# A DLRM tower on eight cores: both layers of a block in one step, gathers of four rows by all fields, block 0 placed by TensorE

**Profile.** The page is one execution under the profiler, slowest core; times in us unless marked ns, Lnnn a source line. Parts: engine busy times, 40 slices in busy tenths (PEclk is TensorE's granted clock), DMA queues, the critical chain, the costliest instruction groups (busy, mean ns, idle before and its releaser), DMA issues.

```text
span 332.9 us, 2683 instructions; the slowest of 8 cores (321.1 to 332.9 us)
## 1 busy us (share of the span) xinstructions
PE 258.5 (78%) x844; PEld 163.3 (49%) x844; DVE 223.3 (67%) x200; ACT 162.9 (49%) x193; POOL 231.3 (69%) x139
## 2 busy tenths in 40 slices
PE   0057534592999889968997899899979897985987
PEld 0023212351657446734674466557636674654555
DVE  0143303933996799679968997899699887949500
ACT  1230204326366636663666377459745964645303
POOL 5787303473599878977898689857957796965800
PEclk9999675598799999999999999899999999996999
DMA  6959949986319964896599469938980997000000
GB/s 164 284 107 235 269 119 243 226 181 146 62 48 244 228 132 140 207 221 116 155 229 218 90 193 224 229 61 233 217 182 4 228 219 186 3 0 1 0 0 0
DMA packets 27584, 50.30 MB, mean 151 GB/s; under 512 B 15633, under 2 KB 20770, under 8 KB 22578
## 3 DMA queue, kind: packets, MB, share of 16 engines
q1 hardware_dynamic: 21858, 46.00, 59.0%
q10 hardware_dynamic: 3664, 3.61, 3.9%
q0 software_dynamic: 2048, 0.53, 1.8%
HBM read 49.34 MB, written 0.79 MB: 151 GB/s over the span
## 4 chain that ended last, share of the span: by engine, by line
DMA 28%; POOL 21%; PE 18%; DVE 16%; issue 11%; ACT 5%; SPq 1%; DVEq 0%; POOLq 0%; ACTq 0%
DMA xrep<-x_rows 18%; POOL z_lo_P L358 12%; POOL emb L347 8%; DVE z_cut L630 6%; PE psum L411 4%; PE psum L422 4%; PE psum L412 4%; DMA x_rows<-emb 3%; DMA emb<-table,index_sb 3%; DMA z<-x_rows 3%; ACT z_hi L544 3%; DVE z_whole L630 3%; DVE psum L630 2%; DVE z_lo_D L638 2%; PE psum L405 2%
## 5 line engine op out<-in xcount | busy, mean ns | idle before, releaser
L358 POOL TENSOR_TENSOR z_lo_P<-z_cut,z_hi 128x1024 fp32r<-128x1024 f32 x70 | 166.6, 2394 | 67.4 <-ACT z_hi L544 67.0
L411 PE MATMUL psum<-z_hi,w_hi 128*128 128x512 f32 x204 | 95.4, 468 | 43.4 <-ACT z_hi L544 43.3
L544 ACT ACTIVATE z_hi<-z_cut 128x1024 fp32r<-128x1024 f32 x70 | 73.6, 1057 | 83.2 <-DVE z_cut L630 80.4
L630 DVE TENSOR_TENSOR z_cut<-xrep,psum 128x1024 f32<-128x1024 f32 x70 | 84.0, 1213 | 18.7 <-DMA xrep<-x_rows 13.1
L412 PE MATMUL psum<-z_hi,w_lo 128*128 128x512 f32 x204 | 84.6, 415 | 0.0
L411 PEld LDWEIGHTS psum<-z_hi,w_hi 128*128 128x128 f32 x204 | 40.7, 200 | 72.2 <-ACT z_hi L544 47.9
L347 POOL DMA_INDIRECT emb<-table,index_sb x64 | 64.2, 1002 | 13.2 <-issue 10.9
L405 PE MATMUL psum<-z_whole,w_full 128*128 128x512 f32 x104 | 52.0, 626 | 4.4 <-DVE z_whole L630 4.4
L412 PEld LDWEIGHTS psum<-z_hi,w_lo 128*128 128x128 f32 x204 | 41.0, 201 | 11.6 <-issue 4.3
L422 PE MATMUL psum<-z_lo_P,w_hi 128*128 128x512 f32 x140 | 46.8, 417 | 0.0
L638 DVE TENSOR_TENSOR z_lo_D<-psum,z_hi 128x1024 fp32r<-128x1024 f32 x32 | 39.0, 1218 | 6.8 <-ACT z_hi L544 6.8
(11 more groups left out here) (36 smaller groups left out, 113.2 us busy)
## 6 DMA issues: line engine op xcount, KB each, us to landing
xrep<-x_rows SPq DMA_DIRECT2D x64, 512.0 KB, 13.3
z<-x_rows SPq DMA_DIRECT2D x7, 1024.0 KB, 7.6
x<-x_rows SPq DMA_DIRECT2D x8, 256.0 KB, 3.2
xrep<-w_cut ACTq DMA_DIRECT2D x1, 1920.0 KB, 12.4
w_full<-w_whole ACTq DMA_DIRECT2D x1, 1024.0 KB, 15.0
emb<-table,index_sb POOLq DMA_INDIRECT x64, 7.6
z<-x_rows SPq DMA_DIRECT2D x4, 256.0 KB, 6.0
x_rows<-emb SPq DMA_DIRECT2D x8, 64.0 KB, 3.7
```

The source lines that it names most:

```text
L358: pool.tensor_tensor(z_lo["P"][:, slot(b, it, "P", LOW_RING["P"]), :, :], z_cut[:, slot(b, it, "P", CUT_RING), :, :], z_hi[:, slot(b, it, ...
L411: pe.matmul(acc, w_hi[:, w, m, :], z_hi[:, z, m, :], start=(first and m == 0), stop=False)
L544: act.activation(z_hi[:, slot(b, it, "DP", HIGH_RING), :, :], z, ACT.Copy).then_inc(hi_ready, 1)
L630: dve.tensor_tensor(z, xrep[:, n % 2, 2 * p:2 * p + 2, :], h.unsqueeze(1).broadcast_to([P, 2, TOK]), ALU.mult).then_inc(z_ready, 1)
```

**Timings so far.**

| what | us |
|---|---|
| time, median of 3 runs (lowest to highest) | 336.4 (334.82 to 336.76) |
| the profiled execution: its own time | 334.66 |
| its span on the slowest core (all cores: 321.1 to 332.9) | 332.9 |
| TensorE busy (844 matmuls) | 258.5 (78%) |
| VectorE busy | 223.3 (67%) |
| ScalarE busy | 162.9 (49%) |
| GpSimd busy | 231.3 (69%) |
| moved by DMA | 50.30 MB, mean 151 GB/s |

**Computes.**

```python
e = stack([tbl_f[ids[:, f]] for f in range(32)], axis=1)       # (2048, 32, 16)
x0 = h = e
for i in range(3):                                             # 128 outputs each
    z = (x0[:, :, None, :] * h[:, None, :, :]).reshape(B, F * G, E)
    y = relu(einsum('oc,bce->boe', W[i], z) + b[i])
    x_keep, h = (y[:, :64], y[:, 64:]) if i != 2 else (y, y)
    xs.append(x_keep)
z = sum(concatenate(xs, axis=1), axis=2)                       # (2048, 256)
h = relu(concatenate([z, dense_ctx], 1) @ W_top1 + b_top1)     # 272 -> 512
h = relu(h @ W_top2 + b_top2)                                  # -> 256
y = h @ W_top3                                                 # -> 1
```

**Modification.**

- There are eight steps instead of nine. Step b takes layer 1 and then layer 2 of the same block b, so `h1` has one PSUM bank instead of two. All steps have the same kinds of items: 8 P, 4 D and 4 F.
- `xrep` of block n is loaded when layer 2 of block n-2 lets go of the buffer, which is now within step n-2 instead of n-1.
- A gather takes 4 rows of all 32 fields instead of 32 rows of 4 fields. A store of a block's rows is contiguous over 128 embedding numbers of a field. Gathers run up to three blocks ahead.
- `x4` and `z0` of block 0 are made on chip: the gathered rows are split, spread over the columns with a mask, and moved to their lanes by ten matmuls with 0/1 matrices, into PSUM.
- The split weights are loaded in two parts. Layer 2's part is issued after block 0's rows have been gathered.
- Layer 1's low passes are all done before layer 2's first item; the places of the smaller operations in a step are set anew.

```diff
-STEPS = BLOCKS + 1
+STEPS = BLOCKS
 TOK = ROWS * EMBED
-GROUPS = P // ROWS
-GATHERS = FIELDS // GROUPS
+GROUPS = P // FIELDS
+GATHERS = ROWS // GROUPS
+WIDE = GATHERS * EMBED
...
-KIND_FIRST = "FFPDPFPD" + "PDPFPDPF"
-KIND_MIDDLE = "PDPFPDPF" + "PDPFPDPF"
-KIND_LATE = "PDPPFPDP" + "PDPPPDPF"
-KIND_LAST = "PDPFPDPF" + "PDPPDPPF"
-KIND = [KIND_FIRST] + [KIND_MIDDLE] * (STEPS - 2 - LATE_STEPS) + [KIND_LATE] * LATE_STEPS + [KIND_LAST]
+KIND = ["PFPDPPDF" + "FPDPPDPF"] * STEPS
...
+ACT_SQ = 1
 ACT_LAYER2 = 3
-ACT_SQ = 0
-ACT_X4 = 1
-ACT_LAYER0 = 9
-ACT_LAYER1 = 12
-DVE_SUM01 = 5
-DVE_SUM2 = 6
-DVE_SQ = 1
-DVE_Z0 = 3
+ACT_X4 = 4
+ACT_LAYER1 = 7
+ACT_LAYER0 = 10
+DVE_SQ = 2
+DVE_SUM2 = 5
+DVE_Z0 = 7
+DVE_SUM01 = 12
 SQ_AFTER = 2
-PE_LAYER0 = 5
-GATHER_AHEAD = 3
-GATHER_AT = (1, 3, 5, 7, 9, 11, 13, 15)
+PE_LAYER0 = 7
+GATHER_NEAR = (1, 3, 6, 7)
+GATHER_FAR = (8, 10, 13, 15)
 WARM = 6
-PE_TOP1 = 10
+PE_TOP1 = 14
...
-        h0 = psum[:, 3, :]
-        h1 = [psum[:, 4, :], psum[:, 5, :]]
+        h0, h1 = psum[:, 3, :], psum[:, 4, :]
+        x4_psum = psum[:, 5, :]
...
+        z0_placed = [psum[:, bank, :] for bank in (6, 7, 1, 2)]
...
+        def after(it, lag):
+
+            return L1_END if it <= L1_END < it + lag else it + lag
+
+        def lows_after(b, it, lag, kind):
+
+            due = [(s, j) for s in (b - 1, b) for j in ALL if of_kind(s, j, kind)
+                   and min(s * N_ITEMS + after(j, lag), STEPS * N_ITEMS - 1) == b * N_ITEMS + it]
+            return due
...
             def store_x(n):
 
                 sp.wait_ge(gathered[n], 16 * GATHERS)
-                for first, fields in ((0, FIELDS), (FIELDS, SHIFTS)):
-                    cs = fields // GROUPS
-                    lane = bass.AP(tensor=x_rows.tensor, offset=x_rows[n, first:first + 1, :].offset,
-                                   ap=[[EMBED, P], [GROUPS * TOK, cs], [1, EMBED]])
-                    sp.dma_start(lane, emb[:, n, 0:cs * EMBED].rearrange("p (c e) -> p c e", c=cs)
-                                 ).then_inc(x_stored[n], 16)
+                sp.dma_start(x_rows[n, 0:FIELDS, :].rearrange("f (r t) -> (f r) t", r=GROUPS), emb[:, n, :]
+                             ).then_inc(x_stored[n], 16)
+                if n:
+                    sp.dma_start(x_rows[n, FIELDS:ROWS_KEPT, :].rearrange("f (r t) -> (f r) t", r=GROUPS),
+                                 emb[0:SHIFTS * GROUPS, n, :]).then_inc(x_stored[n], 16)
 
             def load_x4(n):
                 sp.wait_ge(x_stored[n], 32)
 
-                wait(sp, x4_ready, n)
+                if n == 1:
+                    sp.wait_ge(zsq_ready, 1)
+                    sp.wait_ge(z0_ready, KT0 - 1)
...
             def load_rep(n, g):
 
                 if n >= 2:
-                    sp.wait_ge(z_ready, items_until(n - 1, ITEMS.index((2, 2 * g + 1))))
+                    sp.wait_ge(z_ready, items_until(n - 2, ITEMS.index((2, 2 * g + 1))))
...
-            load_x4(0)
-            for j in range(KT0 - 1):
-                load_z0_tile(0, j)
+            sp.wait_ge(x_stored[0], 16)
...
-            for b in range(BLOCKS - 1):
-                if b == 0:
-                    for g in range(KT // 4):
-                        load_rep(1, g)
-                if b + 2 < BLOCKS:
-                    store_x(b + 2)
-                    load_x4(b + 2)
-                    load_z0(b + 2)
-                if b:
-                    for g in range(KT // 4):
-                        load_rep(b + 1, g)
+            for g in range(KT // 4):
+                load_rep(1, g)
+            for n in range(2, BLOCKS):
+                store_x(n)
+                load_x4(n)
+                load_z0(n)
+                for g in range(KT // 4):
+                    load_rep(n, g)
             load_top()
...
-            for n in range(GATHER_AHEAD):
+            for n in range(2):
                 for c in range(GATHERS):
                     gather(n, c)
+            for c in range(len(GATHER_FAR)):
+                gather(2, c)
             for b in range(STEPS):
                 for it in ALL:
-                    for c in range(GATHERS):
-                        if it == GATHER_AT[c] and b + GATHER_AHEAD < BLOCKS:
-                            gather(b + GATHER_AHEAD, c)
+                    if it in GATHER_NEAR and b + 2 < BLOCKS:
+                        gather(b + 2, len(GATHER_FAR) + GATHER_NEAR.index(it))
+                    if it in GATHER_FAR and b + 3 < BLOCKS:
+                        gather(b + 3, GATHER_FAR.index(it))
                     if of_kind(b, it, "P"):
                         low_part(b, it)
...
+            def place_fields():
+
+                tiles = [(x4_psum, 0)] + [(bank, 1 + j) for j, bank in enumerate(z0_placed)]
+                pe.wait_ge(select_ready, 1)
+                pe.wait_ge(spread_ready, 1)
+                for bank, s in tiles[0:2]:
+                    pe.matmul(bank, select[:, s, :], spread_hi, start=True, stop=False)
+                pe.wait_ge(spread_ready, 2)
+                for bank, s in tiles[0:2]:
+                    mm = pe.matmul(bank, select[:, s, :], spread_lo, start=False, stop=True)
+                    mm.then_inc(tile_placed if s else x4_placed, 1)
+                for bank, s in tiles[2:]:
+                    pe.matmul(bank, select[:, s, :], spread_hi, start=True, stop=False)
+                    pe.matmul(bank, select[:, s, :], spread_lo, start=False, stop=True).then_inc(tile_placed, 1)
...
+            def cut_rows():
+
+                act.wait_ge(gathered[0], 16 * GATHERS)
+                act.activation(emb_hi, emb[:, 0, :], ACT.Copy).then_inc(emb_cut, 1)
+                act.dma_start(w_staged[:, w_parts[1], :, :], w_cut[:, w_parts[1], :, :], max_dma_last_dim=1024
+                              ).then_inc(w_loaded[1], 16)
+                act.wait_ge(x4_placed, 1)
+                act.activation(x4[:, :], x4_psum, ACT.Copy).then_inc(x4_ready, 1)
...
             def end_layer1(n):
 
                 layer_done(act, n, 1)
-                if n >= 2:
+                if n:
                     act.wait_ge(z_ready, items_until(n - 1, L2_END))
-                relu(h1[n % 2][0:HALF, :], acc1[0:HALF, :], bias_sb[0:HALF, 3:4])
-                relu(h1[n % 2][HALF:P, :], acc1[0:HALF, :], bias_sb[0:HALF, 3:4]).then_inc(h1_ready, 1)
+                relu(h1[0:HALF, :], acc1[0:HALF, :], bias_sb[0:HALF, 3:4])
+                relu(h1[HALF:P, :], acc1[0:HALF, :], bias_sb[0:HALF, 3:4]).then_inc(h1_ready, 1)
...
-            act.dma_start(w_staged, w_cut, max_dma_last_dim=1024).then_inc(w_loaded, 16)
+            act.dma_start(w_staged[:, w_parts[0], :, :], w_cut[:, w_parts[0], :, :], max_dma_last_dim=1024
+                          ).then_inc(w_loaded[0], 16)
...
-            act.wait_ge(w_loaded, 16)
-            for part in w_parts:
-                act.activation(w_hi[:, part, :, :], w_staged[:, part, :, :], ACT.Copy).then_inc(w_hi_ready, 1)
+            act.wait_ge(w_loaded[0], 16)
+            act.activation(w_hi[:, w_parts[0], :, :], w_staged[:, w_parts[0], :, :], ACT.Copy).then_inc(w_hi_ready, 1)
+            cut_rows()
             take_squares(0)
-            take_x4(0)
-            act.wait_ge(bias_loaded, 16)
+            act.wait_ge(w_loaded[1], 16)
+            act.activation(w_hi[:, w_parts[1], :, :], w_staged[:, w_parts[1], :, :], ACT.Copy).then_inc(w_hi_ready, 1)
             end_layer0(0)
...
+            def spread_rows():
+
+                mask = bias_sb[:, MASK_AT:MASK_AT + GROUPS].unsqueeze(2).broadcast_to([P, GROUPS, WIDE])
+
+                def spread(out_, rows):
+                    dve.tensor_tensor(out_.rearrange("p (r t) -> p r t", r=GROUPS),
+                                      rows.bitcast(F32).unsqueeze(1).broadcast_to([P, GROUPS, WIDE]), mask,
+                                      ALU.mult).then_inc(spread_ready, 1)
+
+                dve.wait_ge(emb_cut, 1)
+                spread(spread_hi, emb_hi)
+                dve.tensor_tensor(emb_lo, emb[:, 0, :], emb_hi.bitcast(F32), ALU.subtract).then_inc(emb_low, 1)
+                dve.wait_ge(emb_low, 1)
+                spread(spread_lo, emb_lo)
+
+            def placed_product(j):
+                dve.wait_ge(tile_placed, j + 1)
+                dve.wait_ge(x4_ready, 1)
+                dve.tensor_tensor(z0[:, j, :], x4[:, :], z0_placed[j], ALU.mult).then_inc(z0_ready, 1)
...
+            low_weights(0)
+            spread_rows()
+            placed_product(0)
+            placed_product(1)
             cut_squares(0)
-            for j in range(KT0 - 1):
-                shift_product(0, j)
+            for j in range(2, KT0 - 1):
+                placed_product(j)
+            low_weights(1)
             for b in range(STEPS):
                 for it in ALL:
-                    if live(b, it):
-                        products(b, it)
-                    made = lagged(b, it, DVE_LOW_AFTER, "D")
-                    if made:
+                    products(b, it)
```

(90 more changed lines are left out.)

63 lines of the change are left out of this document (28 added, 35 removed).

**Estimate beforehand.** GpSimd's loop was to bound steps with gathers, VectorE those without: start 73 us, seven steps 209.5, drain 11.2, top layers 9.4 and 1.8 between span and time bring 305, stated as 304 us, range 294 to 317.

**Outcome.** The edit saved 6.7% of the run time.

The changed kernel takes 313.84 us (median of 4 runs, 312.89 to 315.19), against 336.58 us before on the same chip (median of 4 runs, 334.82 to 338.44). The ratio is 0.933, with a 95% interval from 0.927 to 0.939: 6.7% faster. The forecast was 304 us with a range of 294 to 317. Some executions of any version run slower, at a lower granted clock on some cores, and the ratios in this document leave those out.

What follows compares the result with a forecast made beforehand.

Steps and rivals of the forecast that it cites:

- the start: First step: the second step again starts near 73 us, this time with layer 2 of block 0 done.
- the drain: After the last product, near 283 us: 11.2 us, plus 9.4 of top layers and 1.8 between span and time.
- The half step at the end goes, and its work fits into idle time at the start: Tail half step, ending at 324.19 us before, is removed; its eight items go where VectorE mostly waited at the start.
- 51.85 us before, about 46 now: First step: block 1's squares, due behind the third product, still wait for queued loads, until about 46 us instead of 51.85.
- four steps of 31 and three of 28.5: Seven steps after the first: four with gathers at 31 us, three without at 28.5, 209.5 us in all.
- long step: Step with gathers: GpSimd's low parts 19.2 us, five gathers 6, layer 1 to layer 2 turn about 6; near 31.
- The short step: Step without gathers: VectorE sets about 28.5 us, twenty passes of 1.21 and some 4 of smaller ones.
- The loop that the prediction described: In steps with gathers, GpSimd's low parts, five gathers and the turn from layer 1 to layer 2: near 31 us.
- Replica waits vanish: In the steps, replicas are loaded half a step further ahead, so waits for them should vanish.
- 3 us at the start: First step: block 0's rows skip DRAM, so its replica loads start about 3 us earlier with nothing ahead of them.
- The way to "slower": Every turn exposes 4.66 us on top of 31.7 us: seven steps take 254, total 349; slower by over 1% had chance 0.04.

**Why the prediction was right, and where it was short.**

The direction and the main mechanism were right; the size was not. The kernel gained 22.7 us where 32 were forecast. The main cause of the outcome is the merge of both layers of a block into one step, with replicas loaded early enough for it: with the merge and the early release alone, the kernel was 5.2% faster than before (ratio 0.948, interval 0.944 to 0.953), and with the other three parts alone (gathers of four rows with contiguous stores, block 0 placed by TensorE, the split weights in two loads) 1.8% faster (329.46 us, ratio 0.982). All of it together gave 6.7%. The merge also brought one pattern of items for all steps, in which GpSimd makes 64 low parts instead of 70; what that is worth by itself was not tested.

The forecast's terms add up to 304.9 us, and three of them came out otherwise: the start 4.6 us longer, the seven steps 6.0 us longer, the drain 0.3 us shorter. That gives the 315.2 us of the profiled execution.

**The half step at the end goes, and its work fits into idle time at the start.** The prediction counted a removed tail against a start that stays at about 73 us. The stretch from the end of the seven full steps to the end of the span fell from 37.35 us to 20.3, and the second step started 4.2 us later, at 77.60 instead of 73.44 us, with layer 2 of block 0 done. VectorE was busy for 33.4 of the first 75 us, against 25.2 before. The mechanism is right, and it is where most of the gain in the span lies.

**The start was mis-sized: "51.85 us before, about 46 now" for the squares of block 1.** On the slowest core they came at 52.18 us. The prediction let everything behind block 0's rows move up with them. But block 1's gathers landed only at 33.4 us, and the store of its rows, 96 KB, then took 11.73 us behind the 4 MB of block 0's replicas. On the quickest core that store took 6.78 us and the squares came at 46.08; the median over the cores went from 53.3 us to 49.2. So the shift is real, but it is not there on the core that ends last, and why the cores differ stays open. With these squares moved four items later in the first step, the first turn to layer 2 came 5.15 us sooner on the slowest core, which shows that program order made VectorE wait there. Only 1.98 us of it were left one step later: block 2's rows, now stored 14.7 us sooner but behind block 1's replicas, took 16.83 us to land and were there only 0.4 us sooner than in the changed kernel. The start costs 4.6 us of the miss (77.60 against 73).

**The steps were mis-sized by more: "four steps of 31 and three of 28.5".** The seven took 215.5 us where 209.5 were forecast. The gathers of blocks 3 to 7 fall into five stretches from turn to turn, not four, and a fifth long step in place of a short one is 2.9 us of the 6.0. The long steps took 31.36 us and the short ones 29.33. The loop that the prediction described is there: in the changed kernel eight low parts and five gathers of GpSimd took 25.3 us and the turn 6.0 us, 31.36 in all. Where layer 2 used an old `h1`, so that nothing waited at the turn, the kernel took 302.39 us, 11.5 us less. Where 40 of the 64 gathers were left out, the first five steps from turn to turn took 29.33 us each, 2.0 us less. The short step had a term at nothing: the prediction gave it 28.5 us of VectorE's passes and no turn, but VectorE was busy for 26.8 us of it and waited 2.5 at the turn. Whether VectorE's passes with the turn or TensorE's own work (busy for 27.6 of these 29.3 us) set that length was not separated.

**Replica waits vanish.** They did: VectorE waited 20.8 us for `xrep` before (13.1, 4.3 and 3.4 us in the three kinds of products), and no such wait is in the list after. The prediction gave the earlier release no gain of its own beyond these waits. It is a condition of the gain. With the replicas released and ordered as before, the merged kernel took 354.93 us, 6.0% slower than the kernel before. There, loads of 15.75 and 18.51 us stood in series with the turn, and steps took 35.6 to 40.9 us. How much of this is the release and how much the order of loads in the queue was not separated.

**The rest of the change.** The prediction gave the placement of block 0 and the larger packets no gain of their own beyond 3 us at the start. Without the merge, these parts moved the second step from 73.44 to 68.35 us on the slowest core and left the steps at 31.8 us, though packets fell from 27584 to 16049.

**The way to "slower"**, a turn of 4.66 us on top of steps of 31.7 us, did not happen. The turns cost 2.4 to 5.4 us each, but within steps of 31.36 us, since the waits for replicas that filled the old steps had gone.

A low part takes GpSimd 2.40 us, where VectorE takes 1.22 for the same shape, and eight of them are 19.2 us of the loop that sets the long steps. The Trainium skill's page GPSIMD Engine Reference, section Elementwise — side-by-side cycle accounting, gives 1.96 times for a two-input add; this trace agrees, with 1.97 times for the subtraction.

**What to carry to other kernels.**

Merging a skewed pipeline into one step pays by the half step that it takes off the end, but it lays a new dependence inside the step, and the buffers must be freed a step earlier than before; check that loads of the length seen in the trace still fit ahead of their use, or the merge is a loss (here 1.060 of the time before, against 0.933). When idle time at the start is to be filled, follow the chain of waits of that idle time to its own source: what a change makes earlier need not pull along, on every core, a small store that lies behind megabytes in the same queue. Shares of time that overlap in a loop are worth less than their sum; take one away and read the new step before counting on the next.

**What the runs showed of the hardware.**

A store of 96 KB took 11.73 us, and one of the same size 16.83 us, behind 4 MB of replicas in the same queue, against a median of 2.1 us for its larger part over the kernel. On the eight cores of one execution the first of these took from 6.78 to 11.82 us. Cutting the number of DMA packets from 27584 to 16049 (those under 512 B from 15633 to 3265) left the length of a steady step as it was, at 31.7 and 31.8 us; in the merged kernel 26688 and 15152 packets went with steps of 31.37 and 31.36 us. In the kernel before, TensorE was granted 0.66 of its full clock from 40 to 75 us, where it idled between products, and after the change 0.80. In the changed kernel the granted clock was 0.50 from 53.0 to 56.5 us, behind 12.4 us in which TensorE had no work, and 1.00 from 57.5 to 61.5 us (the levels of 1.2 and 2.4 GHz); one matmul of 128x512 in the split format started every 0.43 us in the first stretch and every 0.23 us in the second.
